# Attention over all tokens with 424 queries in tiles of 106, rows chosen in the weights, and two heads' stacks filled from SBUF

### Which function is being tuned?

```python
def _L3_attn_ref(q, W_query, W_key, W_val, W_out):
    KEY_DIM = EMBED_DIM // N_HEADS          # 8
    norm = 1.0 / np.sqrt(KEY_DIM)
    Q = jnp.einsum('bsd,hdk->hbsk', q, W_query)
    K = jnp.einsum('bsd,hdk->hbsk', q, W_key)
    V = jnp.einsum('bsd,hdv->hbsv', q, W_val)
    scores = norm * jnp.einsum('hbqk,hbnk->hbqn', Q, K)
    attn = jax.nn.softmax(scores, axis=-1)
    heads = jnp.einsum('hbqn,hbnv->hbqv', attn, V)
    out = jnp.einsum('hbqv,hve->bqe', heads, W_out)
    return out
```

### What was edited?

- A core takes 424 query rows, four tiles of 106, in place of 512 in four of 128.
- The rows are chosen in the query weights (`wq_picked`, four one-hot multiples of `wq`, four accumulating matmuls over shifted windows) and, for the residual, in four multiples of the identity (`picked`), in place of VectorE's sums.
- The key projection is rounded, subtracted and split by halves of 512 columns; all of the keys comes before the queries.
- The stacks of heads 0 and 1 are filled by 36 DMAs from SBUF to SBUF; the DRAM copies remain for the heads from 2 on.
- GpSimd's clearing, with the new weights, moves from the start of this stage to the stage before (`mha_clear`); the first head's clearing on VectorE goes there too.
- The filler matmuls ahead of the loop go from 16 to 6.

```diff
+QW = 106
+QA = QT * QW
+Q_FIRST = QN - QA
...
+DIRECT = 2
...
+def stacked(n):
+
+    return 16 * 18 + 32 * (n // 2)
...
     for half in range(2):
-        last = T.matmul(m.ps[:, half, :], f.wk, m.hT[:, half * BLK:(half + 1) * BLK], start=True, stop=True)
+        T.matmul(m.ps[:, half, :], f.wk, m.hT[:, half * BLK:(half + 1) * BLK], start=True, stop=True).then_inc(s["proj"], 1)
+    pe.wait_ge(s["cleared"], 1)
+    for i, at in enumerate(STARTS):
+        last = T.matmul(m.ps[:, 4, 0:QA], f.wq_picked[:, i, :], m.hpad[:, at + Q_FIRST:at + QN], start=i == 0,
+                        stop=i == SPAN_CORES - 1)
     last.then_inc(s["proj"], 1)
-    pe.wait_ge(s["chosen"], 1)
-    T.matmul(m.ps[:, 4, :], f.wq, f.hsel, start=True, stop=True).then_inc(s["proj"], 1)
...
-    pe.wait_ge(s["subtracted"], 2)
-    pe.wait_ge(s["vx_read"], 3)
-    keep_busy(nc, m, 5, 16)
+    keep_busy(nc, m, 5, 6)
...
-            last = T.matmul(m.ps[:, 2 + 2 * (pair % 2) + e, :], f.kst[n % RING][:, kt * P:(kt + 1) * P], f.qst[n % RING],
+            last = T.matmul(m.ps[:, 2 + 2 * (pair % 2) + e, 0:QA], f.kst[n % RING][:, kt * P:(kt + 1) * P], f.qst[n % RING],
                             start=True, stop=True)
...
-                last = T.matmul(m.ps[32 * g:32 * g + 32, 6 + n % 2, 0:P], f.vst[n % V_RING][:, kt, :],
-                                f.prob[:, kt, g * P:(g + 1) * P], start=kt == 0, stop=kt == BT - 1,
+                last = T.matmul(m.ps[32 * g:32 * g + 32, 6 + n % 2, 0:QW], f.vst[n % V_RING][:, kt, :],
+                                f.prob[:, kt, g * QW:(g + 1) * QW], start=kt == 0, stop=kt == BT - 1,
                                 skip_group_check=True)
...
-    for t in range(QT):
-        T.matmul(m.ps[:, 1, t * P:(t + 1) * P], f.xsel[:, t * P:(t + 1) * P], m.ident, start=t == 0, stop=False,
-                 skip_group_check=True)
+    for i, at in enumerate(STARTS):
+        for t in range(QT):
+            T.matmul(m.ps[:, 1, t * P:(t + 1) * P], f.xT[:, at + t * P:at + (t + 1) * P], f.picked[:, i, :],
+                     start=i == 0 and t == 0, stop=False, skip_group_check=True)
...
-    chosen(f.hsel, m.hpad).then_inc(s["chosen"], 1)
-    V.memset(f.kst[0][64:96, :], 0.0)
-    V.memset(f.qst[0][64:P, :], 0.0)
-    V.memset(f.kst[0][96:P, :], 1.0)
...
-    dve.wait_ge(s["vx_read"], 3)
-    dve.wait_ge(s["cleared"], 1)
-    chosen(f.xsel, f.xT).then_inc(s["chosen"], 1)
...
-        V.tensor_reduce(f.mp[n % 2][:, j:j + 1], m.ps[:, job_at(n, j) % 2, :], AX, ALU.max).then_inc(s["s_read"], 1)
+        V.tensor_reduce(f.mp[n % 2][:, j:j + 1], m.ps[0:QW, job_at(n, j) % 2, :], AX, ALU.max).then_inc(s["s_read"], 1)
...
+def mha_clear(nc, pool, m, s, f):
...
+    pool.wait_ge(m.loaded["l3"], 48)
+    for i in range(SPAN_CORES):
+        G.tensor_scalar(f.wq_picked[:, i, :], f.wq, pick[:, i:i + 1], None, ALU.mult)
+        G.tensor_scalar(f.picked[:, i, :], m.ident, pick[:, i:i + 1], None, ALU.mult)
...
-    for part, (made, k_at, q_at) in enumerate((("rounded", 1, 2), ("rounded", 3, 4), ("subtracted", 3, 4))):
-        sp.wait_ge(s[made], k_at)
+    sp.wait_ge(s["cleared"], 1)
+    for part, (made, at) in enumerate((("rounded", 2), ("rounded", 4), ("subtracted", 4))):
+        sp.wait_ge(s[made], at)
+        for n in range(DIRECT):
+            here = f.k_parts[n * KD:(n + 1) * KD, part, :]
+            for other in range(3):
+                sp.dma_start(f.kst[n][3 * KD * part + other:3 * KD * (part + 1):3, :], here).then_inc(s["stack"][n], 16)
         sp.dma_start(f.scr_k[:, part, :, :], f.k_parts[:, part, :]).then_inc(s["grouped"], 16)
-        sp.wait_ge(s[made], q_at)
+    for part, (made, at) in enumerate((("rounded", 5), ("rounded", 6), ("subtracted", 6))):
+        sp.wait_ge(s[made], at)
+        for n in range(DIRECT):
+            here = f.q_parts[n * KD:(n + 1) * KD, part, :]
+            for other in range(3):
+                sp.dma_start(f.qst[n][3 * KD * other + part:3 * KD * (other + 1):3, :], here).then_inc(s["stack"][n], 16)
         sp.dma_start(f.scr_q[:, :, part, :], f.q_parts[:, part, :]).then_inc(s["grouped"], 16)
...
     sp.wait_ge(s["grouped"], 16 * 6)
-    sp.wait_ge(s["cleared"], 1)
-    for n in range(RING):
+    for n in range(DIRECT, RING):
         stacks(n)
...
                 ln_gpsimd(nc, pool, m, ln, 2 * l + 1)
+                if l == 2:
+                    mha_clear(nc, pool, m, attn_s[3], attn_m[3])
```

More of the change, by code:

```diff
@@ L1320, in mha_tensor @@
     last.then_inc(s["proj"], 1)
-    pe.wait_ge(s["subtracted"], 2)
-    pe.wait_ge(s["vx_read"], 3)
-    keep_busy(nc, m, 5, 16)
+    keep_busy(nc, m, 5, 6)
     def scores_job(n, j):
         if j == 0:
-            pe.wait_ge(s["stack"][n % 2], 32 * (n // 2 + 1))
+            pe.wait_ge(s["stack"][n % 2], stacked(n))
         if j == AHEAD + 1 and n > 0:
@@ L1334, in scores_job @@
             pe.wait_ge(s["s_read"], 2 * QT * n + j - (1 if j == AHEAD else 2) + 1)
-        T.matmul(m.ps[:, job_at(n, j) % 2, :], f.qst[n % RING][0:MAX_AT, (j // 2) * P:(j // 2 + 1) * P],
+        T.matmul(m.ps[0:QW, job_at(n, j) % 2, :], f.qst[n % RING][0:MAX_AT, (j // 2) * QW:(j // 2 + 1) * QW],
                  f.kst[n % RING][0:MAX_AT, (j % 2) * BLK:(j % 2 + 1) * BLK], start=True, stop=True).then_inc(s["s_made"], 1)
@@ L1342, in turn_maxima @@
             pe.wait_ge(s["s_read"], 2 * QT * (n + 1) + 1)
-        T.transpose(m.ps[0:QT, job_at(n, TURN) % 2, 0:P], f.mcol[:, :], m.ident).then_inc(s["s_made"], 1)
+        T.transpose(m.ps[0:QT, job_at(n, TURN) % 2, 0:QW], f.mcol[:, :], m.ident[0:QW, 0:QW]).then_inc(s["s_made"], 1)
     def exponents(n, pair):
@@ L1349, in exponents @@
             pe.wait_ge(s["mrow"][n % 2], 16 * (n // 2 + 1))
+        if job == 0:
+            pe.wait_ge(s["vx_read"], 3)
         if job >= 2:
@@ L1373, in turn @@
         pe.wait_ge(s["osum"], n + 1)
-        T.transpose(m.ps[:, 6 + n % 2, P:2 * P], f.osum[n % 2], m.ident).then_inc(s["o_turned"], 1)
+        T.transpose(m.ps[0:QW, 6 + n % 2, P:2 * P], f.osum[n % 2], m.ident).then_inc(s["o_turned"], 1)
     def jobs(n, first, last):
@@ L1403, in mha_tensor @@
     turn(HEADS - 1)
-    pe.wait_ge(s["chosen"], 2)
     pe.wait_ge(s["s_read"], HEADS * 2 * QT)
     pe.wait_ge(s["mneg"], HEADS)
-    for t in range(QT):
-        T.matmul(m.ps[:, 1, t * P:(t + 1) * P], f.xsel[:, t * P:(t + 1) * P], m.ident, start=t == 0, stop=False,
-                 skip_group_check=True)
+    for i, at in enumerate(STARTS):
+        for t in range(QT):
+            T.matmul(m.ps[:, 1, t * P:(t + 1) * P], f.xT[:, at + t * P:at + (t + 1) * P], f.picked[:, i, :],
+                     start=i == 0 and t == 0, stop=False, skip_group_check=True)
     pe.wait_ge(s["normed"], 1)
     for t in range(QT):
-        last = T.transpose(m.ps[:, 0, t * P:(t + 1) * P], f.o[:, t, :], m.ident)
+        last = T.transpose(m.ps[:, 0, t * QW:(t + 1) * QW], f.o[:, t, :], m.ident[0:QW, 0:QW])
     last.then_inc(s["out"], 1)
@@ L1431, in cut @@
         return ap.rearrange("p (a b) -> p a b", b=BLK)
[L1434 to L1440, removed]
+    for half in range(2):
+        act.wait_ge(s["proj"], half + 1)
+        A(f.k_parts[:, 0, half * BLK:(half + 1) * BLK], m.ps[:, half, :], ACT.Copy).then_inc(s["rounded"], 1)
+    for half in range(2):
+        act.wait_ge(s["subtracted"], half + 1)
+        cols = slice(half * BLK, (half + 1) * BLK)
+        A(f.k_parts[:, 1, cols], f.k_rest[:, cols], ACT.Copy).then_inc(s["rounded"], 1)
+    act.wait_ge(s["proj"], 3)
+    A(f.q_parts[:, 0, :], m.ps[:, 4, 0:QA], ACT.Copy).then_inc(s["rounded"], 1)
+    act.wait_ge(s["subtracted"], 5)
     A(f.q_parts[:, 1, :], f.q_rest, ACT.Copy).then_inc(s["rounded"], 1)
     for half in range(2):
-        act.wait_ge(s["proj"], half + 3)
+        act.wait_ge(s["proj"], half + 4)
         A(f.v[:, :, 4 * half:4 * half + 4, :].rearrange("p h t v -> p t h v"),
           m.ps[:, 2 + half, :].rearrange("p (t h v) -> p t h v", t=4, h=HEADS), ACT.Copy).then_inc(s["vx_read"], 1)
-    act.wait_ge(s["proj"], 5)
+    act.wait_ge(s["proj"], 6)
     A(cut(f.xT[:, P:P + SEQ]), banks(6, 2), ACT.Copy).then_inc(s["vx_read"], 1)
@@ L1452, in collect @@
             act.wait_ge(s["o_turned"], n - 1)
-        A(f.osum[n % 2], m.ps[:, 6 + n % 2, 0:P], ACT.Copy).then_inc(s["osum"], 1)
+        A(f.osum[n % 2], m.ps[:, 6 + n % 2, 0:QW], ACT.Copy).then_inc(s["osum"], 1)
     def place(n):
@@ L1457, in place @@
         A(f.all[:, n * QT * WIDTH:(n + 1) * QT * WIDTH].rearrange("p (g v) -> p g v", v=WIDTH),
-          m.ps[:, 6 + n % 2, P:2 * P].rearrange("p (g v) -> p g v", g=QT)[:, :, 0:WIDTH], ACT.Copy).then_inc(s["o_read"], 1)
+          m.ps[0:QW, 6 + n % 2, P:2 * P].rearrange("p (g v) -> p g v", g=QT)[:, :, 0:WIDTH], ACT.Copy).then_inc(s["o_read"], 1)
     def negate(n):
@@ L1464, in negate @@
             act.wait_ge(s["mparts"], n)
-        A(f.mneg[:, :], m.ps[0:QT, job_at(n, TURN) % 2, 0:P], ACT.Copy, scale=-1.0).then_inc(s["mneg"], 1)
```

(82 more changed lines are left out.)

### What did one profiled run look like?

How to read it: one execution, slowest core, us unless ns; L and a number is a source line. 1 busy time by engine, 2 the same in 40 slices (tenths; PEclk the granted TensorE clock), 3 DMA queues, 4 the chain that set the end, 5 groups by cost and what they waited for, 6 DMA issues and landing times.

```text
span 1136.4 us, 25296 instructions; the slowest of 8 cores (1127.7 to 1136.4 us)
## 1 busy us (share of the span) xinstructions
PE 926.2 (82%) x10590; PEld 570.2 (50%) x10590; DVE 655.0 (58%) x1245; ACT 601.0 (53%) x1315; POOL 328.9 (29%) x409
## 2 busy tenths in 40 slices
PE   4577999788796579799879998678898887887885
PEld 4364445576663123344514344245666666565664
DVE  2783202795305799410567673566777776776863
ACT  2752413755214744221326566255777776776775
POOL 1012001011101000100412221645757475665651
PEclk9655999755577799999969899698999999999997
DMA  8000000200000000000024110411422422413120
GB/s 277 5 3 1 1 0 13 94 4 4 1 0 1 1 0 1 0 1 0 16 67 129 45 33 3 133 39 38 124 82 93 114 92 72 134 43 105 39 71 8
DMA packets 15297, 53.47 MB, mean 47 GB/s; under 512 B 2528, under 2 KB 5648, under 8 KB 13648
## 3 DMA queue, kind: packets, MB, share of 16 engines
q1 hardware_dynamic: 14464, 48.63, 14.7%
q10 hardware_dynamic: 720, 3.24, 0.9%
HBM read 31.29 MB, written 1.43 MB: 29 GB/s over the span
## 4 chain that ended last, share of the span: by engine, by line
issue 28%; PE 21%; DVE 17%; POOL 14%; ACT 7%; POOLq 6%; DMA 4%; DVEq 2%; SPq 1%; ACTq 1%
POOL arena L2231 6%; DVE arena L1245 5%; POOL arena L2222 4%; POOLq L2254 4%; DVE arena L2093 2%; PE ps L1335 2%; PE ps L1887 2%; PE ps L1757 2%; ACT arena L1990 2%; ACT arena L1978 2%; PE ps L1778 2%; PE ps L1366 2%; POOL arena L2209 2%; DMA scr_m<-arena 1%; PE ps L1354 1%
## 5 line engine op out<-in xcount | busy, mean ns | idle before, releaser
L1757 PE MATMUL ps<-arena,pack_tern 128*128 128x512 f32 x228 | 112.6, 631 | 8.8 <-ACT arena L1962 8.8
L839 PE MATMUL ps<-arena,pack_tern 128*128 128x512 f32 x256 | 110.4, 593 | 3.1 <-DVE arena L882 3.1
L256 POOL TENSOR_SCALAR rstd<-mv 128x2 f32<-128x2 f32 (+1 forms) x23 | 5.3, 229 | 365.1 <-DVE mv L229 364.5
L1527 DVE TENSOR_REDUCE arena<-ps 128x1 f32<-128x512 f32 x128 | 82.4, 686 | 33.4 <-PE ps L1335 32.8
L2222 POOL TENSOR_TENSOR arena<-arena 128x1024 f32<-128x1024 f32 x38 | 89.7, 2360 | 22.1 <-DVE arena L2098 22.1
L1135 PE MATMUL ps<-arena,pack_const 128*128 128x512 f32 x128 | 66.4, 646 | 23.8 <-DVE arena L1245 23.7
L1473 ACT ACTIVATE arena<-ps 128x1024 f32<-128x1024 f32 x64 | 65.6, 1024 | 36.2 <-PE ps L1354 35.7
L1990 ACT ACTIVATE arena<-ps,arena 128x64 f32<-128x64 f32 x304 | 66.1, 332 | 31.7 <-DVE arena L2120 31.7
L839 PEld LDWEIGHTS ps<-arena,pack_tern 128*128 128x128 f32 x256 | 48.5, 190 | 65.1 <-issue 60.3
L1245 DVE TENSOR_TENSOR_SCAN arena<-arena 128x1024 f32<-128x1024 f32 x32 | 71.3, 2279 | 6.6 <-ACT arena L1197 3.6
L2231 POOL TENSOR_TENSOR arena<-arena 128x1024 f32<-128x1024 f32 x38 | 72.4, 1904 | 5.5 <-issue 0.2
(11 more groups left out here) (299 smaller groups left out, 2027.9 us busy)
## 6 DMA issues: line engine op xcount, KB each, us to landing
arena<-arena SPq DMA_DIRECT2D x57, 256.0 KB, 3.9
arena<-in_deep SPq DMA_DIRECT2D x5, 1600.0 KB, 8.7
pack_tern<-in_tern SPq DMA_DIRECT2D x2, 2888.0 KB, 14.2
arena<-in_deep SPq DMA_DIRECT2D x5, 1049.5 KB, 5.8
arena<-arena SPq DMA_DIRECT2D x32, 128.0 KB, 2.3
arena<-scr_k SPq DMA_DIRECT2D x16, 144.0 KB
arena<-in_deep ACTq DMA_DIRECT2D x3, 662.5 KB, 4.0
arena<-in_mod SPq DMA_DIRECT2D x4, 384.0 KB, 7.5
```

The source lines that it names most:

```text
L839: last = T.matmul(m.ps[:, n % 8, :], w[:, k, j * P:(j + 1) * P], src[:, k, cols], start=k == 0, stop=k == HB - 1)
L1527: V.tensor_reduce(f.mp[n % 2][:, j:j + 1], m.ps[:, job_at(n, j) % 2, :], AX, ALU.max).then_inc(s["s_read"], 1)
L1757: last = T.matmul(m.ps[:, at + half, :], f.xa[:, f.at(t)], w.wqkv[:, j * INNER + half * BLK:j * INNER + (half + 1) * BLK], start=True, sto ...
```

### How long did it take before?

| | |
|---|---|
| median of 3 runs | 1144.27 us (1141.48 to 1186.68) |
| profiled execution | 1138.31 us |
| its span, the slowest core | 1136.4 us (the cores: 1127.7 to 1136.4) |
| mean granted TensorE clock of that core | 0.870 |
| TensorE busy | 926.2 us, 82% |
| VectorE, ScalarE, GpSimd busy | 655.0, 601.0, 328.9 us |
| the attention stage, first instruction to the last value matmul | 557.95 to 704.25 us |
| its 128 score matmuls, 128 exponent matmuls, 1,024 value matmuls, busy | 46.9, 40.1, 42.1 us |
| its 128 row maxima on VectorE, busy | 82.4 us |
| its 64 exp on ScalarE, busy | 65.6 us |

### Faster or slower?

New time over old: 1.0078, so slower.

The changed kernel takes 1152.01 us (median of 4 runs, 1149.14 to 1152.64) against 1143.24 us before: a ratio of 1.0078, with a 95% interval from 1.0045 to 1.0112. It is slower, by about 9 us. The profiled execution after took 1152.45 us, its slowest core 1150.7. One run of the kernel before was disturbed (1186.68), and such runs are left out of every ratio and every mean over runs here.

A forecast was written before the change was run, and what follows sets the result against it. The attention loop was taken as bound by a sync queue chain of 7.0 us a head. About 5 us from the loop and 2 us ahead of it made about 7 to 8 us less: 1136 us, range 1127 to 1146.

The forecast's parts named there:

- The price of a fill: Ahead of the attention loop: a small issue costs 0.25 us, so 36 fills take 9 us and 2 us are gained.
- the stores: Ahead of the loop, on the same queue as the fills: six stores, about 3.5 us as estimated.
- The way to the other side: Start of the stage: at 0.5 us an issue, head 0's stack lands 7 to 9 us later; 1148 us, no own chance.
- The loop: Attention loop: shorter query streams give 0.2 us in eleven heads, some 0.6 in five others; about 5 us in all.
- Choosing rows in the weights: Ahead of the loop: frees VectorE of work that the sync queue would hide anyhow; no gain counted.
- The residual matmuls at the end: End of the attention stage: the extra matmuls fit into a wait, at no cost.

### Why was the prediction wrong?

The forecast was 1136 us, 1127 to 1146, and a small gain; the kernel got slower, 1152.01 us against 1143.24. The chance of 0.91 for a change within 2% was well placed, as the ratio is 1.0078; the direction was not. Step by step:

- **The price of a fill was taken from the wrong row; this is the step that failed.** "A small issue costs 0.25, so the fills are 9 us": the 36 fills from SBUF to SBUF were priced by an issue that reloads three rows from DRAM, and so the first score was to come 2 us earlier than before. A fill takes 0.66 us of the sync queue, and 36 of them with the six stores, which write the parts to DRAM, keep it busy for 27.6 us without a gap (the stores, forecast at about 3.5 us, took 3.1). In the forecast's own sum, 0.41 us more for each of the 33 fills up to head 0's last one is 13.5 us: from 2 us earlier to 11.5 later; 11.1 was measured. The first score matmul came 29.4 us behind the start of the attention stage, against 18.3. This is the main cause of the slowdown: with the fills alone taken back, all heads going by way of DRAM, the first score came at 14.1 us and the kernel took 1134.28 us, 0.993 of before, where the full change takes 1.0078. Filling one head in place of two gave 19.4 us and 1142.2; the same bytes in 24 issues in place of 36 gave 21.6 and 1146.72. The start follows the number of issues ahead of that matmul, 0.65 to 0.67 us each.
- **A better row was there.** The trace before has copies from SBUF to SBUF on the same queue, in the last feed-forward part, and they show 0.53 to 0.64 us an issue (start, length, engine, line, output and input):

```profile
838.91 0.53 SPq L2286 DMA_DIRECT2D arena<-arena  x1
839.49 0.58 SPq L2287 DMA_DIRECT2D arena<-arena  x1
840.11 0.58 SPq L2288 DMA_DIRECT2D arena<-arena  x1
840.74 0.64 SPq L2289 DMA_DIRECT2D arena<-arena  x1
```

- **The way to the other side was the right one.** The forecast named fills of 0.5 us in place of 0.25 as the strongest way in which the kernel gets slower, and gave 1148 us for it; the fills were dearer still. It was left outside the range, which ended at 1146.
- **The loop was right in its mechanism, and in size partly by luck.** A fall of about 5 us was forecast, from shorter query streams while the chain of stack loads and maxima stays: 0.2 us in each of eleven heads, 0.6 in five that follow TensorE. The means fell by 4.6. But from the seventh head on every head got 0.29 to 0.45 us shorter, as means of the eight cores, so one term was too small, the other too large, and they nearly cancelled. A head whose chain runs through the sync queue took 6.5 us in place of 7.0; the store of the maxima took 2.5 us there in place of 2.8, where the forecast left the transfers as they were.
- **Choosing rows in the weights was held to be worth nothing, since the queue would hide it.** Behind the fills it was hidden. With the fills taken back, the stage's start is 4.2 us shorter than in the kernel before, with keys ahead of queries, weights picked, and clearing done earlier, all together. Runs did not tell them apart, but the trace before shows where most of it lay. VectorE chose rows until 562.06 and cleared until 564.14, and only then subtracted the keys (L1513), whose rounding by ScalarE was done at 561.05:

```profile
558.00 1.58 DVE L1501 TENSOR_SCALAR arena<-hpad,pack_const 128x512 f32<-128x512 f32 x1 [1.23 <-ACTq L120]
559.66 2.40 DVE L1503 SCALAR_TENSOR_TENSOR arena<-hpad,pack_const,arena 128x512 f32<-128x512 f32 x3
...
564.52 1.23 DVE L1513 TENSOR_TENSOR arena<-ps,arena 128x1024 f32<-128x1024 f32 x1
```

The last part of the queries was made 10.75 us behind the start of the stage on all eight cores before, and 7.25 on six of the eight with the fills taken back (9.9 on the other two).
- **The residual matmuls at the end, 16 in place of 4, were to fit into a wait; they did not.** 32 records of 3.75 us stand where 8 of 1.06 us stood, and the turn of the heads' output began 1.6 us after its input was ready (713.58 to 715.21). This is a term that the sum had at nought.
- **The part behind the change was not in the sum at all.** It grew by 5.4 us in the profiled executions, and by about 3 as an estimate over all runs. Of the 5.4, about 3.5 are pauses of TensorE at fixed places of its instruction stream, 10.4 us before and 13.9 after, with one of 4 to 6 us at a new place on every core. They end 1.2 to 1.7 us after a packet of the profile's instruction queue has landed, so they are very likely waits for the next instructions. With the fills taken back and the number of TensorE instructions ahead brought to the old one (three of the residual's four windows left out), the pause at the new place was gone on every core. Its share of the measured time is not settled, as that kernel took 1134.39 us, no different from 1134.28 with the fills alone taken back.

The Trainium skill, in "DMA: Bandwidth & Descriptors", section "Rules for kernel authors", says to coalesce many small transfers into one large one, since under 64 KB one pays mostly overhead. The trace agrees: three fills of 8 rows took 2.0 us of the sync queue, one of 24 rows with the same bytes 0.7. The Trainium skill, on the same page, section "Issuing engines are not separate DMA queues", says that issuing from several engines saves only the sequencer's time to initiate, "which is usually small relative to the DMA itself". Here it is not small: an issue is 0.62 us of the 1.75 from the start of head 0's last fill to its data, and the issues in a row ahead of that fill take 24.5 us; the measurement decides.

### What carries over to other kernels?

A transfer that leaves DRAM out saves one round trip (7.4 us here), once; it is paid for with every issue on the queue that starts it. So count the issues ahead of the first consumer and price them from a row of the same kind, from SBUF to SBUF here. Head 0's 18 fills ahead of all else on the queue were not tried; with the first issue 2.7 us behind the start of the stage, 0.66 us each and 1.75 to the data, an estimate is about 16 us to the first score, still later than the 14.1 by way of DRAM. A mixed change is judged part by part: here one part of it cost 15 us at the start of its stage and the rest was worth 8, and undoing the number of heads filled directly turned a kernel slower by 0.8% into one faster by 0.7%. Compare the stages behind the change too before a small difference is put down to it: TensorE's pauses here moved over 200 us behind the instructions that were added.

### What did the runs show of the hardware that was not expected?

- An SBUF-to-SBUF fill takes 0.62 us of the sync queue, 0.66 from start to start, for 8 rows of 2,048 bytes as for 8 rows of 848, and 0.7 for 24 rows of 2,048; a reload of three rows from DRAM takes 0.25.
- TensorE stood still for 4 to 6 us, with no releaser in the profile, at the same statement on all eight cores. The place moved when the number of its instructions ahead went from 1,402 to 1,422 matmul records, and back.
- All 272 such pauses of over 0.9 us behind the loop, in six traces, ended 1.2 to 1.7 us after a packet of 16,384 bytes on the profile's instruction queue had landed. At the new place the packet started 1.3 to 4.1 us into the pause, elsewhere at most 1.1.
